# Axial attention block: a step of work becomes a block of eight sequences instead of a quad of four

### What is the reference?

```python
def _mha(x, qw, qb, kw, kb, vw, vb, pw, pb, rel):
    ...
    att = jnp.einsum('bhndi,bhndj->bhnij', q, k) * HD ** (-0.5)
    ...
    att = jax.nn.softmax(att + bias[None, None], axis=-1)
    out = jnp.einsum('bhnij,bhndj->bhnid', att, v)
    out = out.reshape(Bx, Hx, Wx, NH * HD).transpose(0, 3, 1, 2)
    return _conv1x1(pw, pb, out) + x
...
ax, ay = jnp.split(x, 2, axis=1)
ax = _mha(ax, ...)
ay = _mha(ay.transpose(0, 1, 3, 2), ...).transpose(0, 1, 3, 2)
net = _conv1x1(cp_w, cp_b, jnp.concatenate([ax, ay], axis=1))
net = net * ls1[None] + x
h = jax.nn.gelu(_conv1x1(m1_w, m1_b, net), approximate=False)
out = _conv1x1(m2_w, m2_b, h)
return out * ls2[None] + net
```

### What does the change do?

A phase now has two steps, one for each block of eight sequences. A step of TensorE does all 64 score matmuls of the next block, all 24 weighing matmuls of this one, its four query heads, half of an MLP, the eight transposes of the next block, and two heads' projections. Scores stay in two adjacent PSUM banks, shared with the queries. Each softmax operation covers 16 rows x 56 = 896 columns instead of 448, and the subtraction writes in place. `u` has one buffer instead of two, the transposed probabilities have two sets, the weighed rows four banks, and projections share the first two of these. The orders of all engines are rewritten to match, and the first product of a block's MLP chain (compress) follows five phases behind instead of six, at the end of a phase, with the other parts six behind. Longer stretches of removed lines are left out of the diff; they are in the kernel above.

```diff
-QUADS = 4 * PHASES
+STEPS = 2 * PHASES
...
-LAG = 6
+LAG = 5
...
+        u = sb("u", [P, ROWS, NH, L])
+
+        score = sb("score", [QR, 2, QW])
+        expd = sb("expd", [QR, 2, QW])
+        row_max = sb("row_max", [QR, 16])
+        row_sum = sb("row_sum", [QR, 16])
+        row_rec = sb("row_rec", [QR, 16])
+        prob = sb("prob", [QR, 16, PAD])
+        pt_hi = [sb(f"pt{k}_hi", [P, 2, NH * L], F32R) for k in range(2)]
+        pt_lo = [sb(f"pt{k}_lo", [P, 2, NH * L], F32R) for k in range(2)]
...
+        ps_s = ctx.enter_context(nc.psum_tensor("ps_s", [P, 2, 512], F32))
+        ps_un = [ps_s[:, 0], ps_s[:, 1]]
+        ps_z = [bank(f"ps_z{n}") for n in range(4)]
+        ps_o = ps_z[0:2]
+        ps_pt = ps_z[2:4]
...
+            def scores(s, hs):
+                pe.wait_ge(u_out, 4 * s + 4)
+                for kk in range(2):
+                    for pair in range(2):
+                        for hp in range(2):
+                            for sq in range(2):
+                                n = 4 * kk + 2 * sq + pair
+                                at = ((kk * 2 + pair) * 2 + sq) * L
+                                for h in range(2):
+                                    last = mm(ps_s[PAD * h:PAD * h + L, hp, at:at + L], u[:, n, 2 * hp + h, :],
+                                              xs[:, hs, n * L:(n + 1) * L], start=True, stop=True)
                 last.then_inc(s_done, 1)
 
...
+            def probs_t(s):
+                pe.wait_ge(prob_made, s + 1)
+                if known(s):
+                    pe.wait_ge(z0_out, 2 * s)
+                    pe.wait_ge(z1_out, 2 * s)
+                    pe.wait_ge(z0_lo_made, 2 * s)
+                    pe.wait_ge(z1_lo_made, 2 * s)
+                for kk in range(2):
+                    for n in range(4):
+                        pair, hp = n // 2, n % 2
+                        first = 8 * hp + 4 * kk + 2 * pair
+                        last = nc.tensor.transpose(ps_pt[kk][:, n * P:n * P + QR],
+                                                   prob[:, first:first + 2, :].rearrange("p s j -> p (s j)"),
+                                                   ident[0:QR, 0:QR])
+                    last.then_inc(pt_done, 1)
+
+            def weigh(s, hs):
+                pe.wait_ge(xthi_made, s + 1)
+                pe.wait_ge(xtlo_made, s + 1)
+                for kk in range(2):
+                    pe.wait_ge(pthi_made, 2 * s + kk + 1)
+                    pe.wait_ge(ptlo_made, 2 * s + kk + 1)
+                    if kk == 0 and known(s):
+                        pe.wait_ge(o_out, 4 * s)
+                    for pair in range(2):
+                        for n, (x_part, p_part) in enumerate(((xt_lo, pt_hi), (xt_hi, pt_lo), (xt_hi, pt_hi))):
+                            for sq in range(2):
+                                at = slice(PAD * sq, PAD * sq + L)
+                                to = ps_z[2 * kk + sq][:, 0:2 * NH * L].rearrange("p (n a i) -> p n a i", a=2, i=LQ)
+                                last = mm(to[:, :, pair, :], x_part[at, hs, 2 * kk + pair, :],
+                                          p_part[kk][at, pair, :].rearrange("p (n i) -> p n i", i=LQ),
+                                          start=(n == 0), stop=(n == 2))
+                    last.then_inc(z_done, 1)
+
+            def query(q, hs, br, h):
+                s = 2 * q + hs
                 pe.wait_ge(xhi_made[hs], q + 1)
-                pe.wait_ge(xlo_made, 2 * q + hs + 1)
-                three(ps_un[bk][:, 0:BLK], u_hi[:, br, h], u_lo[:, br, h], x_hi[:, hs, :], x_lo[:, hs, :],
+                pe.wait_ge(xlo_made, s + 1)
+                if known(s):
+                    if h < 2:
+                        pe.wait_ge(added, s)
+                    else:
+                        pe.wait_ge(u_out, 4 * s + h - 1)
+                elif h >= 2:
+                    pe.wait_ge(u_out, h - 1)
+                three(ps_un[h % 2][:, 0:BLK], u_hi[:, br, h], u_lo[:, br, h], x_hi[:, hs, :], x_lo[:, hs, :],
                       True, True).then_inc(u_done, 1)
 
...
             def phase(q, cur, prev, later, c=None, buf=0):
...
+                s = 2 * q
+                scores(s + 1, 1)
+                weigh(s, 0)
+                if later is not None:
+                    query(q + 1, 0, later[0], 0)
+                    query(q + 1, 0, later[0], 1)
+                if c is not None and known(c):
+                    expand(c - 1, (0, 1))
+                if later is not None:
+                    query(q + 1, 0, later[0], 2)
+                    query(q + 1, 0, later[0], 3)
+                if prev is not None:
+                    project(s, 0, prev[0], 2, 1 - buf)
+                if c is not None and known(c):
+                    expand(c - 1, (2, 3))
+                probs_t(s + 1)
+                if prev is not None:
+                    project(s, 0, prev[0], 3, 1 - buf)
+
+                s = 2 * q + 1
+                if later is not None:
+                    scores(s + 1, 0)
+                weigh(s, 1)
+                if later is not None:
+                    query(q + 1, 1, later[0], 0)
+                    query(q + 1, 1, later[0], 1)
+                if c is not None and known(c):
+                    contract(c - 1, 0)
+                if later is not None:
+                    query(q + 1, 1, later[0], 2)
+                    query(q + 1, 1, later[0], 3)
+                if c is not None and known(c):
+                    contract(c - 1, 1)
+                project(s, 1, cur[0], 0, buf)
+                if later is not None:
+                    probs_t(s + 1)
+                project(s, 1, cur[0], 1, buf)
+                if c is not None:
+                    if isinstance(c, int) and c == FIRST:
+                        late_compress(c)
+                    else:
+                        compress(c)
 
...
+            def softmax_a(s, br):
+                dve.wait_ge(s_done, s + 1)
+                if known(s):
+                    dve.wait_ge(exped, s)
+                nc.vector.tensor_tensor(score[:, :, :].rearrange("p h (n j) -> p h n j", j=L),
+                                        ps_s[0:QR, :, 0:QW].rearrange("p h (n j) -> p h n j", j=L),
+                                        rel[:, br].unsqueeze(2).to_broadcast([QR, 2, 8, L]),
                                         ALU.add).then_inc(added, 1)
-                dve.wait_ge(added, g + 1)
-                nc.vector.tensor_reduce(row_max[:, :], score[:, :].rearrange("p (n j) -> p n j", j=L), AX_X,
+                dve.wait_ge(added, s + 1)
+                nc.vector.tensor_reduce(row_max[:, :], score[:, :, :].rearrange("p h (n j) -> p (h n) j", j=L), AX_X,
                                         ALU.max).then_inc(maxed, 1)
...
+                dve.wait_ge(maxed, s + 1)
+                rows_of = score[:, :, :].rearrange("p h (n j) -> p (h n) j", j=L)
+                nc.vector.tensor_tensor(rows_of, rows_of, row_max[:, :].unsqueeze(2).to_broadcast([QR, 16, L]),
                                         ALU.subtract).then_inc(shifted, 1)
 
...
+            def softmax_b(s):
+                dve.wait_ge(exped, s + 1)
+                rows_of = expd[:, :, :].rearrange("p h (n j) -> p (h n) j", j=L)
+                nc.vector.tensor_reduce(row_sum[:, :], rows_of, AX_X, ALU.add).then_inc(summed, 1)
+                dve.wait_ge(summed, s + 1)
+                if known(s):
+                    dve.wait_ge(prob_made, s)
                 nc.vector.reciprocal(row_rec[:, :], row_sum[:, :]).then_inc(inverted, 1)
...
+                dve.wait_ge(inverted, s + 1)
+                if known(s):
+                    dve.wait_ge(pt_done, 2 * s)
+                nc.vector.tensor_tensor(prob[:, :, 0:L], rows_of, row_rec[:, :].unsqueeze(2).to_broadcast([QR, 16, L]),
                                         ALU.mult).then_inc(prob_made, 1)
 
...
             def phase(q, cur, later, c=None, buf=0):
...
+                s = 2 * q
+                if c is not None and known(c):
+                    add_net(c - 1, nets[0], ps_mlp, 16 * c, mo[:, 0:2])
+                softmax_a(s + 1, cur[0])
+                weighed_lo(s, 0, buf)
+                softmax_b(s + 1)
+                if later is not None:
+                    columns_hi(q + 1, 1)
+                if c is not None and known(c):
+                    hidden_hi(c - 1, 0, 2)
+                    hidden_lo(c - 1)
+                    hidden_hi(c - 1, 2, 1)
+                    hidden_hi(c - 1, 3, 1)
+                probs_lo(s + 1)
+
+                s = 2 * q + 1
+                late = isinstance(c, int) and c == FIRST
+                if c is not None:
+                    add_input_y(c, cpin_late if late else hid)
+                if later is not None:
+                    softmax_a(s + 1, later[0])
+                weighed_lo(s, 1, buf)
+                if c is not None and known(c):
+                    add_out(c - 1, 0, nets[0], ps_mlp)
```

(202 more changed lines are left out.)

360 lines of the change are left out of this document (101 added, 259 removed).

### What did one profiled run look like?

The page is one execution under the profiler, slowest core; times in us unless marked ns, Lnnn a source line. Parts: engine busy times, 40 slices in busy tenths (PEclk is TensorE's granted clock), DMA queues, the critical chain, the costliest instruction groups (busy, mean ns, idle before and its releaser), DMA issues.

```text
span 1865.4 us, 54544 instructions
## 1 busy us (share of the span) xinstructions
PE 1822.5 (98%) x18208; PEld 1657.8 (89%) x18208; DVE 1674.8 (90%) x2783; ACT 1283.1 (69%) x2508; POOL 691.2 (37%) x568
## 2 busy tenths in 40 slices
PE   7888999999999999999999999999999999999998
PEld 5677999999999999999999999999999999999877
DVE  6889999999999999999999999999999999999865
ACT  4767777777776777777777767776777777777631
POOL 1422433433333333333333333333333333333343
PEclk9999999999999999999999999999999999999999
DMA  4111112121211111111212121111111121212111
GB/s 131 41 31 41 61 51 69 49 69 49 69 44 59 54 59 59 59 59 49 69 49 69 49 67 43 62 55 59 59 59 59 49 69 49 69 46 67 38 60 50
DMA packets 54275, 107.26 MB, mean 58 GB/s; under 512 B 7632, under 2 KB 27088, under 8 KB 54224
## 3 DMA queue, kind: packets, MB, share of 16 engines
q1 hardware_dynamic: 54080, 106.56, 18.1%
q10 hardware_dynamic: 144, 0.02, 0.0%
HBM read 80.86 MB, written 25.69 MB: 57 GB/s over the span
## 4 chain that ended last, share of the span: by engine, by line
PE 92%; DVE 3%; issue 2%; DMA 1%; POOL 1%; ACT 1%; SPq 0%; DVEq 0%; ACTq 0%
PE ps_score L405 11%; PE ps_mlp L366 11%; PE ps_mlp L364 11%; PE ps_mlp L365 11%; PE ps_z L437 10%; PE ps_un L364 10%; PE ps_un L366 10%; PE ps_un L365 10%; PE ps_pt L416 6%; DVE z_lo L854 1%; DVE score L811 1%; DVE row_max L816 1%; PE ps_z L364 0%; DVE hid_hi L905 0%; ACT u L634 0%
## 5 line engine op out<-in xcount | busy, mean ns | idle before, releaser
L1032 POOL TENSOR_TENSOR xt_lo<-xt,xt_hi 128x512 fp32r<-128x512 f32 x112 | 144.1, 1287 | 439.9 <-ACT xt_hi L646 439.9
L634 ACT ACTIVATE u<-ps_un,u_bias 128x448 f32<-128x448 f32 x448 | 266.6, 634 | 27.6 <-PE ps_un L366 22.5
L854 DVE TENSOR_TENSOR z_lo<-ps_z,z_hi 128x448 fp32r<-128x448 f32 x448 | 256.9, 615 | 0.2 <-ACT z_hi L666 0.2
L364 PE MATMUL ps_un<-z_hi,o_lo 128*128 128x224 f32 x896 | 245.6, 274 | 9.6 <-DVE z_lo L854 7.9
L666 ACT ACTIVATE z_hi<-ps_z 128x448 fp32r<-128x448 f32 x448 | 220.5, 544 | 37.9 <-PE ps_z L437 33.9
L365 PE MATMUL ps_un<-z_lo,o_hi 128*128 128x224 f32 x896 | 245.9, 274 | 0.0
L366 PE MATMUL ps_un<-z_hi,o_hi 128*128 128x224 f32 x896 | 245.7, 274 | 0.0
L839 DVE TENSOR_TENSOR prob<-expd,row_rec 120x448 f32<-120x448 f32 x224 | 237.6, 1061 | 7.7
L1027 POOL TENSOR_TENSOR x_lo<-xs,x_hi 128x448 fp32r<-128x448 f32 x112 | 144.3, 1288 | 268.5 <-DVE x_hi L805 235.5
L405 PE MATMUL ps_score<-xs,u 128*56 128x56 f32 x7168 | 233.6, 218 | 0.3 <-issue 0.3
L405 PEld LDWEIGHTS ps_score<-xs,u 128*56 128x56 f32 x7168 | 204.4, 132 | 26.0 <-issue 0.7
(11 more groups left out here) (152 smaller groups left out, 4932.7 us busy)
## 6 DMA issues: line engine op xcount, KB each, us to landing
xs<-xseq SPq DMA_DIRECT2D x112, 224.0 KB, 2.7
xt<-xtok SPq DMA_DIRECT2D x224, 112.0 KB
x_tail<-xtail SPq DMA_DIRECT2D x53, 448.0 KB, 3.3
out<-net SPq DMA_DIRECT2D x53, 448.0 KB, 2.5
xs<-xtail SPq DMA_DIRECT2D x3, 448.0 KB, 3.9
out<-u SPq DMA_DIRECT2D x3, 448.0 KB, 2.7
ay<-wq SPq DMA_DIRECT2D x2, 256.0 KB, 4.1
ay<-wk SPq DMA_DIRECT2D x2, 256.0 KB, 5.0
```

The lines of the kernel that those rows point to most:

```text
L364: mm(ps, w_lo, a_hi, start=first, stop=False)
L634: nc.scalar.activation(u[:, hs, :, h, :], ps_un[bk][:, 0:BLK].rearrange("p (s i) -> p s i", i=L), ACT.Identity, bias=u_bias[:, br, h:h + 1 ...
L854: nc.vector.tensor_tensor(weighed(z_lo, buf, k, sq), weighed_ps(sq), weighed(z_hi, buf, k, sq).bitcast(F32), ALU.subtract).then_inc(made, 1)
```

### What were the times without the change?

| quantity | value |
|---|---|
| time before, median of 3 | 1865.17 us (1864.73 to 1865.34) |
| the profiled execution's own time | 1867.22 us |
| its span in the profile | 1865.4 us |
| TensorE busy (matmuls) | 1822.5 us, 98% |
| VectorE busy | 1674.8 us, 90% |
| ScalarE busy | 1283.1 us, 69% |
| GpSimd busy | 691.2 us, 37% |
| mean granted clock of TensorE | 0.997 |

### What happened to the run time?

The edit cost 0.81% of the run time.

The changed kernel takes 1881.42 us (median of 7, 1875.85 to 1887.80) against 1865.34 us (median of 7, 1864.68 to 1868.51) for the kernel before on the same chip: ratio 1.0081, 95% interval 1.0059 to 1.0102. It is slower by 16 us. The forecast was 1850 us, faster, with a range up to 1900.

What follows compares the result with a forecast made beforehand. The prediction took TensorE to bound the steady part (busy all 850 us), VectorE close behind at 93%. From 1865 us it took 36 saved by fewer changes of kind and added 21 of new waits: 1850 us, range 1820 to 1900.

Steps and rivals of the forecast that it cites:

- 21 us given back in waits: New TensorE waits from shared query/score banks, single u buffer and 896-column softmax: roughly 15 + 6 = 21 us.
- TensorE's saving: Fewer changes between kinds of matmul on TensorE: 0.65 us per phase, 36 us over 56 phases.
- VectorE's relief: 12 fewer VectorE operations per phase at 0.15 us each: about 1.8 us off some 30 us per phase.
- the give-back in the steady phases: TensorE's new waits for VectorE in phases with the MLP: roughly 15 of the 21 us given back.
- the late probabilities of the phase's second half: Second half's softmax probabilities come some 0.3 us after TensorE wants them, by adding up VectorE's order after scores.
- its strongest way to slower: VectorE's backlog delays queries 0.6 and transposes 0.8 us every phase: 78 us against 36 saved, about 1907 us; slower 0.35.
- six phases without the MLP: There the probabilities come about 1 us late per phase: 6 of the 21 us given back.

### Why was the prediction wrong?

The prediction said 1850 us, faster: 36 us saved by fewer changes of kind on TensorE, 21 us given back in waits. The kernel became 16 us slower (1881.42 against 1865.34 us).

**The main cause.** The new grouping of matmuls is worth what it should be, but VectorE's order takes it all back in every steady phase, and the start loses some 10 us on top. A steady phase takes 32.07 us where the kernel before takes 31.94. With three operations of the MLP moved behind parts of the softmax in VectorE's order, and nothing else changed, it takes 31.05 us, and the kernel 1836.62 us, 30 us under the kernel before. The forecast had each steady phase 0.35 us shorter and it is 0.13 us longer; over some 50 phases that is 24 of the 31 us between forecast and time.

**TensorE's saving: right, and undersized.** The prediction counted the extra 0.1 us at each change between projections, weighing, scores and transposes, and put 0.65 us a phase on having fewer of them. Free of waits the phase is 31.94 - 31.05 = 0.89 us shorter, about 44 us over some 49 phases instead of 36. By the starts of TensorE's matmuls, weighing is 0.37 us a phase shorter in that run, scores 0.29, queries 0.16 and transposes 0.08: the prediction had counted 0.6 for the visits to weighing and only 0.05 for all others.

**VectorE's relief: right, and no gain.** It predicted 0.15 us for each of 12 operations less per phase, 1.8 us. An addition of 896 columns takes 1086 ns, two of 448 took 1244, and VectorE's busy time fell by 153 us, 2.7 us a phase. That buys nothing where the last operation before a wait is late; VectorE was idle 1.26 us right before the input addition.

**The step that failed** is the give-back in the steady phases. The prediction summed only the late probabilities of the phase's second half, 0.3 us a phase; the runs show 1.03 us (32.07 - 31.05). The 0.3 us was about right: moving the first output tile and the input's split behind the softmax took 0.31 us off the phase and brought the kernel to 1862.21 us. But the wait of the queries for the score addition, because both use the same two banks, stood in the sum at nothing, and at 0.6 us only in its strongest way to slower. That wait is real in every steady phase: 29.2 us in 46 waits, and moving the input addition alone behind the softmax's first part took 0.66 us off the phase and brought the kernel to 1848.60 us, 33 us less. Its size was seen ahead; that it was likely was not. What was overlooked is why the addition is late: it stands behind an operation that waits for ScalarE's last projection output (it starts at 1013.18 us, after 1.26 us of idle time) and that then takes 1.39 us instead of 0.62. GpSimd works on the same sum's other half at that time:

```profile
1012.95 1.14 POOL L1095 TENSOR_TENSOR hid<-ax,x_tail 128x448 f32<-128x448 f32 x1
```

Later in VectorE's order, with nothing of GpSimd beside it, the same addition takes 0.62 us. By the Trainium skill (SBUF — State Buffer, Who interferes with whom) a VectorE operation with two inputs in SBUF contends with a GpSimd operation that reads SBUF, since VectorE's second input comes through the read interface that both share. The trace agrees: 1.38 to 1.40 us where GpSimd's addition has started 0.23 us earlier, 0.62 us once it is moved; and where VectorE's starts first (178.49 us, GpSimd's 0.04 us later) it takes 0.63 us and GpSimd's 1.58 instead of 1.14. How the 0.66 us divide between the idle time and this longer addition was not tried; by the rows, the addition's extra 0.77 us alone is as long as the queries' wait.

**The start: the chain as forecast, the clock left out.** The prediction put 6 us on six phases without the MLP, 1 us each. Where TensorE has its full clock that is what they cost: 24.9 us in the changed kernel against 24.0 before. But the first transposes of the eighth phase's blocks come at 207.79 us in the kernel before and at 222.82 us in the changed one:

```profile
207.79 0.64 PE L416 MATMUL ps_pt<-ident,prob 120*128 120x120 f32 x4
```

```profile
222.82 1.03 PE L423 MATMUL ps_z<-ident,prob 120*128 120x120 f32 x8
```

That is 15.0 us, of which an estimated 3 to 6 are no loss: the new order has done 2024 matmuls by then and the old one 1995, and a matmul more takes 0.1 to 0.2 us. From there to the end both kernels take the same (1657.6 and 1656.8 us): the work done earlier, and the last phases, which are shorter, make up for the 0.13 us lost in each steady phase. In the start each step is scores, then a chain of 7.9 us on VectorE (addition, maximum and subtraction over 896 columns; the low parts of the weighed rows, which also free the banks that the transposes write; then sum, reciprocal and product), then transposes. TensorE has too little beside it without the MLP and waits 1.3 to 1.8 us a step. With the maximum and subtraction left out there on all but 56 columns, a phase at the full clock fell from 24.9 to 22.86 us and the kernel by 20 us, to 1861.42.

**The clock took part, and the prediction had no term for it.** In several stretches of the start TensorE's granted clock fell to its lower level, 1.2 GHz. Phases with the same 266 matmuls take 24.9 us at a mean clock of 1.00 and 30.68 us at 0.83 (1.00 is 2.4 GHz). Before each fall TensorE had waited: from 105 to 108 us it was busy for 0.42 us, and from 111 to 114 us the clock was 0.50. By the Trainium skill (TensorE: Matmul & The Clock Gate, What's actually happening) a monitor sets the clock gate by how busy the engine has been recently, and the throttled state is the default. The trace agrees in so far as every fall comes behind waits. It does not show which wait brings one: in the two phases at 24.9 us TensorE waits 1.3 and 1.8 us in their two steps and keeps its clock, and in the run with only the output tile and the split moved the second of them, in the same order, takes 28.04 us at 0.88.

By these rows the clock cost the changed kernel an estimated 11 us in three phases (30.68 us, and 26.54 at 0.94, against 24.9; 30.94 at 0.89 against 26.89 at 1.00 in the run with only the output tile and the split moved). The kernel before lost some 4 us so in two phases (25.96 and 26.24 us, at 0.97 and 0.96, against 24.0). The difference of 7 us is as large as the longer chain's 5 to 6, and it varies from run to run. It was not tried which of the start's new ties (the longer passes, or the banks shared with the weighed rows) weighs more.

### What carries over to other kernels?

When one engine is full, a regrouping must be judged by the latest operation that each of its waits hangs on: write down the other engine's order in front of that operation, with what each entry itself waits for, and put everything the wait does not need behind it. A bank shared by two products, as by scores and queries here, ties the second one to the operation that empties the bank. Longer operations save busy time but can lengthen a chain: look at the phases with the least other work, where it shows first.

### What did the runs show of the hardware?

- Most changes of kind of matmul cost TensorE about 0.1 us even with all operands ready; the one from projections to transposes costs nothing (0.12 us from start to start, 0.11 between two projections). Four visits of 32 scores took 0.97 us each, two of 64 take 1.80; four of 12 weighings took 0.86 us each, two of 24 take 1.53. Free of waits, the phase is 0.89 us shorter with the same 18208 matmuls in the kernel.
- Waits at the start can cost more than their length, since the clock can fall behind them (the same 266 matmuls in 24.9 us at 1.00, in 30.68 at 0.83). With this goes a scatter of times: the changed kernel's runs lie between 1875.85 us (mean clock 0.993) and 1887.80 us (0.990), 12 us, those of the kernel before within 4 us.
- An addition with both inputs in SBUF took 1.38 to 1.40 us beside one of GpSimd that had started 0.23 us earlier, 0.62 us without it. The softmax's product, also with both inputs in SBUF, took 1.82 us beside an operation of GpSimd that had started 0.43 us earlier, and 1.09 us where GpSimd's started 0.79 us after it.
